# Moving the combination of 14 token tiles, and their ternary product, into the first eight attention units of a two-layer transformer kernel

## What was changed

The combination stage keeps tiles 0 to 17. Tiles 18 to 31 (`NC + m`, m from 0 to 13) are combined in the attention: two of them in each of units 0 to 6, with their ternary product as four quarter fills (8 matmuls of 256 columns) each in rounds 24 to 31 of the unit behind. Their halves of 512 columns are scaled and added by GpSimd, the second expert row and the statistics are VectorE's, the square roots are made by ScalarE from a logarithm and an exponential, GpSimd writes the normalised tile, and it is turned in two fills ("x"). The four weight stagings stand closer together. The load of `wo_b` and of the bias goes from the start of the attention to unit 8, and its buffer elsewhere; the new buffers share the room of `xr`, `xo` and `fbx`, whose first use is behind unit 8's start.

```diff
+NC = 18
 # combination: every range(NT) becomes range(NC); stagings:
-        if n in (10, 18, 26):
-            sp_weights(K, e, (n - 2) // 8)
+        if n in (5, 9, 13):
+            sp_weights(K, e, (n - 1) // 4)
...
-        if j % 4 == 3:
-            act_weights(K, e, j // 4)
+        if j % 2 == 1:
+            act_weights(K, e, j // 2)
 # rounds():
+        if u < 7:
+            for at, (m, h) in zip((24, 25, 27, 28), itertools.product(range(2 * u, 2 * u + 2), range(2))):
+                R[first + at].append(("x", NC + m, h))
+        if 1 <= u < 8:
+            for at, (m, q) in zip(range(24, 32), itertools.product(range(2 * u - 2, 2 * u), range(4))):
+                R[first + at].insert(0, ("f", NC + m, q))
 # GpSimd, in units 0 to 6:
+    def gather(m):
+        for i in range(2):
+            e.indirect_dma_start(out=K.cy[:, m % 2, i, :], out_offset=None, in_=K.yd[:, :], ...)
+    def first(m, half):
+        e.tensor_scalar(out=K.cu[:, c], in0=K.cy[:, m % 2, 0, c], scalar1=K.g0[...], scalar2=K.nb[...], op0=ALU.mult, op1=ALU.add)
+    def residual(m, half):
+        o = e.tensor_tensor(out=K.cX[:, m % 4, c], in0=K.cX[:, m % 4, c], in1=K.cu[:, c], op=ALU.add)
+    def normed(m, half):
+        o = e.tensor_scalar(out=K.cxr[:, m % 2, c], in0=K.cX[:, m % 4, c], scalar1=K.cinv[...], scalar2=K.cnb[...],
+                            op0=ALU.mult, op1=ALU.add)
+    def merging(u, at):
+        if at == 4: first(a, 0)
+        elif at == 5: first(a, 1); residual(a, 0)
+        elif at == 6: residual(a, 1)
+        elif at == 7: first(b, 0)
+        elif at == 8: first(b, 1); residual(b, 0)
+        elif at == 9: residual(b, 1)
+        elif at in (18, 19): normed(a, at - 18)
+        elif at == 20: normed(b, 0); normed(b, 1)
+        elif at == 30 and u < 6:
+            e.wait_ge(K.c_cb, 2 * u + 2)
+            gather(a + 2); gather(b + 2)
 # VectorE:
+        if at in (8, 9): second(a, at - 8)
+        elif at == 10: e.drain(); stats(a, 0); stats(a, 1)
+        elif at in (12, 13): second(b, at - 12)
+        elif at == 14: e.drain(); stats(b, 0); stats(b, 1); moments(u)
+        elif at == 17: scales(u)
 # evictions of the new fills:
+            e.tensor_copy(out=K.xn[:, 4 * h:4 * h + 4, tok(n)], in_=bank...)
+            e.scalar_tensor_tensor(out=x, in0=bank, scalar=K.csf[...], in1=x, op0=ALU.mult, op1=ALU.add)
 # ScalarE, ahead of exponential 32 of units 0 to 6:
+    def roots(j):
+        e.wait_ge(K.c_mv, j + 1)
+        e.activation(out=K.cln[:], in_=K.cva[:, j % 2, :], func=AF.Ln).then_inc(K.c_ln, 1)
+        e.wait_ge(K.c_ln, j + 1)
+        e.activation(out=K.csd[:, j % 2, :], in_=K.cln[:], func=AF.Exp, scale=0.5).then_inc(K.c_sd, 1)
```

More of the change, by code:

```diff
@@ L30, with had @@
 YR = 4
+NC = 18
+def had(j, k):
+    return len(range(j, NC, k))
 def sems(nc, st, names):
@@ L196, in alloc @@
         p = lambda n, s, dt: tile(s2, "left", n, s, dt)
+        p("wo_b", [128, G, 1024], BF16)
         p("sqs", [128, 4, 256], BF16)
@@ L206, in alloc @@
         p("va", [128, 2, 16, 2, 2, 66], BF16)
-        p("wo_b", [128, G, 1024], BF16)
         p("sexp", [128, 4, 1024], BF16)
@@ L211, in alloc @@
         p("oh", [128, 2, 512], BF16)
[L212 to L216, removed]
+        with contextlib.ExitStack() as s3:
+            r = lambda n, s, dt: tile(s3, "left", n, s, dt)
+            r("xr", [128, 4, 512], F32)
+            r("xo", [128, 4, 512], F32)
+            r("fbx", [128, 1024], F32)
+        with contextlib.ExitStack() as s3:
+            r = lambda n, s, dt: tile(s3, "left", n, s, dt)
+            r("cy", [128, 2, 2, 1024], BF16)
+            r("cX", [128, 4, 1024], F32)
+            r("cu", [128, 1024], F32)
+            r("cxr", [128, 2, 1024], BF16)
+            r("c7", [128, 2, 12], F32)
+            r("cmv", [128, 2, 2, 2], F32)
+            r("cva", [128, 2, 4], F32)
+            r("cln", [128, 4], F32)
+            r("csd", [128, 2, 4], F32)
+            r("cinv", [128, 2, 4], F32)
+            r("csf", [128, 2, 2], F32)
+            r("cnb", [128, 2, 2], F32)
+        p("gap", [128, 8560], F32)
         p("wqk_b", [128, 2, G, 256], BF16)
@@ L226, in alloc @@
     D.update(sems(nc, st, "wst_in w_qk w_v w_o o_one v_one ohl_in p_fill v_fill p_sim a_ex p_av v_att o_sq o_xb fbx_in v_prod a_lnc a_cb"))
+    D.update(sems(nc, st, "c_u c_cb c_mv c_ln c_sd c_sp c_xr"))
     for n, k in (("x_in", XR), ("xn_st", 4), ("x1_st", XR), ("ws_in", 2),
@@ L229, in alloc @@
                  ("y_in", YR), ("res_in", YR), ("xf_st", 8),
-                 ("kx_sw", 2), ("qx_sw", 2), ("oh_st", 4), ("xo_st", 4)):
+                 ("kx_sw", 2), ("qx_sw", 2), ("oh_st", 4), ("xo_st", 4), ("cy_in", 2), ("cx_in", 4)):
         D[n] = [st.enter_context(nc.semaphore(f"{n}{j}")) for j in range(k)]
@@ L815, in pool_combine @@
 def pool_combine(K, e):
-    for n in range(NT):
+    for n in range(NC):
         if n >= YR:
@@ L835, in sp_combine @@
     sp_weights(K, e, 0)
-    for n in range(NT):
-        if n + YR < NT:
+    for n in range(NC):
+        if n + YR < NC:
             e.wait_ge(K.v_cb, n + 1)
             load(n + YR)
-        if n in (10, 18, 26):
-            sp_weights(K, e, (n - 2) // 8)
+        if n in (5, 9, 13):
+            sp_weights(K, e, (n - 1) // 4)
         if n >= 3:
             store(n - 3)
-    for n in range(NT - 3, NT):
+    for n in range(NC - 3, NC):
         store(n)
@@ L859, in act_combine @@
     first(0)
-    for j in range(NT // 2):
+    for j in range(NC // 2):
         two = slice(2 * j, 2 * j + 2)
-        if j + 1 < NT // 2:
+        if j + 1 < NC // 2:
             first(j + 1)
@@ L938, in dve_combine @@
         scales(j)
-    ternary(NT // 2 - 2)
-    ternary(NT // 2 - 1)
+    ternary(NC // 2 - 2)
+    ternary(NC // 2 - 1)
 NU = 16
@@ L991, in rounds @@
         R[k], outs = outs[:room] + R[k], outs[room:]
-    assert len(outs) == 6
+    assert len(outs) == 6 and max(map(len, R)) == 2
     return R
@@ L1099, in pool_attn @@
     e.memset(K.va[:, :, :, :, :, 64:66], 1.0).then_inc(K.o_one, 1)
-    e.dma_start(out=K.wo_b[:], in_=K.wout.rearrange("(kg p) m -> p kg m", p=128)).then_inc(K.w_o, 16)
+    def gather(m):
+        for i in range(2):
+            e.indirect_dma_start(out=K.cy[:, m % 2, i, :], out_offset=None, in_=K.yd[:, :],
+                                 in_offset=bass.IndirectOffsetOnAxis(ap=K.posi[:, i, NC + m:NC + m + 1], axis=0)).then_inc(K.cy_in[m % 2], 16)
+    def first(m, half):
+        n = NC + m
+        c = slice(512 * half, 512 * half + 512)
+        if half == 0:
+            e.wait_ge(K.cy_in[m % 2], 32 * (m // 2 + 1))
+        e.tensor_scalar(out=K.cu[:, c], in0=K.cy[:, m % 2, 0, c], scalar1=K.g0[:, n:n + 1], scalar2=K.nb[:, n:n + 1], op0=ALU.mult, op1=ALU.add)
+        if half == 1:
+            e.drain()
+    def residual(m, half):
+        c = slice(512 * half, 512 * half + 512)
+        if half == 0:
+            e.wait_ge(K.cx_in[m % 4], 16 * (m // 4 + 1))
+        o = e.tensor_tensor(out=K.cX[:, m % 4, c], in0=K.cX[:, m % 4, c], in1=K.cu[:, c], op=ALU.add)
+        if half == 1:
+            o.then_inc(K.c_u, 1)
+            e.drain()
+    def normed(m, half):
+        c = slice(512 * half, 512 * half + 512)
+        if half == 0:
+            e.wait_ge(K.c_sp, m // 2 + 1)
+            if m >= 2:
+                e.wait_ge(K.p_fill, NFILL["x", NC + m - 2, 1] + 1)
+        o = e.tensor_scalar(out=K.cxr[:, m % 2, c], in0=K.cX[:, m % 4, c], scalar1=K.cinv[:, m // 2 % 2, 2 + m % 2:3 + m % 2], scalar2=K.cnb[:, m // 2 % 2, m % 2:m % 2 + 1],
+                            op0=ALU.mult, op1=ALU.add)
+        if half == 1:
+            o.then_inc(K.c_xr, 1)
+    def merging(u, at):
+        a, b = 2 * u, 2 * u + 1
+        if at == 4:
+            first(a, 0)
+        elif at == 5:
+            first(a, 1)
+            residual(a, 0)
+        elif at == 6:
+            residual(a, 1)
+        elif at == 7:
+            first(b, 0)
+        elif at == 8:
+            first(b, 1)
+            residual(b, 0)
+        elif at == 9:
+            residual(b, 1)
+        elif at in (18, 19):
+            normed(a, at - 18)
+        elif at == 20:
+            normed(b, 0)
+            normed(b, 1)
+        elif at == 30 and u < 6:
+            e.wait_ge(K.c_cb, 2 * u + 2)
+            gather(a + 2)
+            gather(b + 2)
     def biased(fills):
@@ L1105, in biased @@
                 i = NOUT[f[0:4]]
-                e.wait_ge(K.res_in[i % 4], 16 * (NT // YR + i // 4 + 1))
+                e.wait_ge(K.res_in[i % 4], 16 * (had(i % 4, YR) + i // 4 + 1))
                 x = K.xr[:, i % 4, :]
@@ L1126, in pool_attn @@
             biased(ROUND[k + 3])
-        if k == 4:
+        if k == 0:
+            for j in range(8):
+                e.wait_ge(K.xf_st[j], 16 * had(j, 8))
+            gather(0)
+            gather(1)
+        if u < 7:
+            merging(u, at)
+        if k == 8 * 32 + 2:
+            e.wait_ge(K.p_fill, NFILL["f", NT - 1, 3] + 1)
```

(96 more changed lines are left out.)

## The program it belongs to

```python
# layer 0: residual, four-head gated product, shared and routed experts (top 2 of 16)
xn = _layernorm(x)
x = x + _L0_attn_ref(xn, ...) + _L0_ffn_ref(xn, ...)      # ffn ends: return u + routed + shared
# layer 1
xn = _layernorm(x)
x = x + _L1_attn_ref(xn, gamma, w_qkv, w_out) + _L1_ffn_ref(xn, weight, alpha, bias)

# _L1_attn_ref: x/norm(x)*32*(gamma+1) @ w_qkv, 16 heads of 64, softmax over 2048 keys, @ w_out
# _L1_ffn_ref:  ternary weights of -1, 0, 1 (threshold 0.7*mean|w|)
out = einsum('bsd,od->bso', input, w_ternary * alpha) + bias
```

## Where the time went without the edit

| what | value |
|---|---|
| time, median of 3 runs | 2416.02 us (2414.66 to 2424.16) |
| profiled execution | 2417.18 us, span of the slowest core 2415.6 us |
| spans of the 8 cores | 2396.7 to 2415.6 us |
| busy over the span | PE 85%, ACT 63%, DVE 38%, POOL 28% |
| 1043.73 to 1247.88 us, the combination | 204.15 us: DVE busy 169.97, PE 141.17, ACT 125.45, POOL 65.80; DMA share 0.82, 265 GB/s; granted clock 0.89 |
| 1320 to 1820 us, in units 0 to 7 | 500 us: ACT busy 493.14, PE 462.69, DVE 161.98, POOL 115.83; DMA share 0.18 |
| 1820 to 2220 us, in units 8 to 13 | 400 us: ACT busy 387.87, PE 390.15, DVE 150.85, POOL 117.50; DMA share 0.25 |

### Its profile

One profiled execution on the slowest core, in us unless ns is written; L12 is line 12 of the kernel. 1 busy time (PEld: TensorE's weight loads), 2 busy tenths in 40 slices (PEclk: granted clock), 3 DMA queues, 4 the chain that ended last, 5 costly groups with the idle time before them and its releaser, 6 DMA issues.

```text
span 2415.6 us, 55238 instructions; the slowest of 8 cores (2396.7 to 2415.6 us)
## 1 busy us (share of the span) xinstructions
PE 2044.3 (85%) x20483; PEld 1267.6 (52%) x20578; DVE 922.6 (38%) x2028; ACT 1520.4 (63%) x1610; POOL 681.6 (28%) x767
## 2 busy tenths in 40 slices
PE   0225999999758999847789999999999999999999
PEld 0223444444324445423357666666666666666667
DVE  3325443344312321159873333333333333333323
ACT  1543343433112222247638999999999999999984
POOL 2431112111134444333322212222222323222224
PEclk9998999999979999979899999999999999999999
DMA  9666789999697676769961212111211332221236
GB/s 200 220 220 110 110 159 155 155 149 165 147 298 227 191 251 184 203 202 305 282 190 57 61 45 63 35 52 37 63 44 52 87 89 80 89 62 46 77 111 201
DMA packets 148799, 330.47 MB, mean 137 GB/s; under 512 B 25766, under 2 KB 74918, under 8 KB 144700
## 3 DMA queue, kind: packets, MB, share of 16 engines
q0 software_dynamic: 36368, 125.46, 25.9%
q1 hardware_dynamic: 100652, 180.50, 24.3%
q10 hardware_dynamic: 11520, 20.98, 2.4%
HBM read 397.08 MB, written 117.51 MB: 213 GB/s over the span
## 4 chain that ended last, share of the span: by engine, by line
PE 70%; DMA 12%; DVE 6%; ACT 5%; issue 4%; DVEq 3%; SPq 1%; POOL 0%; ACTq 0%; POOLq 0%
PE pbH L1257 11%; PE pbH L1216 11%; PE pbH L1271 9%; PE pbH L762 9%; PE pbH L1233 5%; DMA wsl<-wb,widx 5%; PE pbH L602 5%; PE pbH L1242 5%; PE pbH L572 5%; PE pbH L613 5%; DMA xt<-x 4%; ACT sexp L1324 3%; PE pbH L617 2%; DVE x1r L909 1%; PE pbH L1220 1%
## 5 line engine op out<-in xcount | busy, mean ns | idle before, releaser
L1324 ACT ACTIVATE sexp<-pbH,ebs 128x1024 bf16<-128x1024 f32 x1024 | 1063.6, 1126 | 46.6 <-PE pbH L1257 33.9
L1271 PE MATMUL pbH<-va,sexp 128*128 128x65 bf16 x8192 | 339.7, 193 | 32.8 <-DVE att L1396 22.4
L1271 PEld LDWEIGHTS pbH<-va,sexp 128*128 128x128 bf16 x8192 | 312.6, 97 | 63.7 <-issue 52.9
L1257 PE MATMUL pbH<-qx,kx 64*128 64x512 bf16 x2048 | 321.4, 382 | 19.5 <-ACT sexp L1324 18.3
L762 PE MATMUL pbH<-wsl,xgT 128*128 128x512 bf16 x1242 | 297.4, 390 | 46.4 <-DMA wsl<-wb,widx 43.2
L775 ACT CAST yb<-pbH 128x1024 bf16<-128x1024 f32 x80 | 81.0, 1012 | 329.4 <-PE pbH L762 329.4
L1216 PE MATMUL pbH<-xn,wqk_b 128*128 128x256 bf16 x2048 | 265.0, 273 | 3.4 <-SPq L237 2.2
L1216 PEld LDWEIGHTS pbH<-xn,wqk_b 128*128 128x128 bf16 x2048 | 181.7, 97 | 125.3 <-issue 106.8
L762 PEld LDWEIGHTS pbH<-wsl,xgT 128*128 128x128 bf16 x1280 | 124.2, 100 | 187.2 <-issue 61.5
L1119 POOL TENSOR_TENSOR sqs<-kx 128x256 bf16<-128x256 bf16 x128 | 78.3, 612 | 480.3 <-DVE kx L1343 473.7
L670 ACT ACTIVATE sg<-pbH 128x1024 bf16<-128x1024 f32 x64 | 65.5, 1023 | 178.1 <-PE pbH L602 178.1
(11 more groups left out here) (201 smaller groups left out, 2670.3 us busy)
## 6 DMA issues: line engine op xcount, KB each, us to landing
xt<-x SPq DMA_DIRECT2D x64, 512.0 KB, 7.4
wb<-Wr POOLq DMA_DIRECT2D x16, 2048.0 KB, 21.4
yd<-yb ACTq DMA_DIRECT2D x80, 256.0 KB, 2.5
x1d<-xt SPq DMA_DIRECT2D x32, 512.0 KB, 17.3
x1p<-x1d SPq DMA_DIRECT2D x32, 512.0 KB, 7.5
x1f<-x1r SPq DMA_DIRECT2D x32, 512.0 KB, 6.5
xr<-x1f SPq DMA_DIRECT2D x64, 256.0 KB, 3.8
out<-xo SPq DMA_DIRECT2D x64, 256.0 KB, 2.5
```

The lines of the kernel that those rows point to most:

```text
L1257: m = e.matmul(out=K.pb[2 * (t % 3) + half][:], lhsT=K.kx[rows, u % 2, lay, jb * 128:(jb + 1) * 128], rhs=K.qx[rows, u % 2, lay, c * TC:(c ...
L1271: m = e.matmul(out=K.pb[6][:, i * 66:i * 66 + 65], lhsT=K.sexp[:, t % 4, half * 512 + i * 128:half * 512 + (i + 1) * 128], rhs=K.va[:, (u ...
L1324: e.activation(out=K.sexp[:, t % 4, :], in_=K.pbH[t % 3][:, 0:1024], func=AF.Exp, bias=K.ebs[:, u % 2, 4 * h + c:4 * h + c + 1]).then_inc( ...
```

## Forecast, written ahead of the run

Combination bound by VectorE's pace when loads are in time, early attention units by ScalarE; 2416 - 73 (combination) + 30 (attention) = 2373 us, 8 in 10 between 2350 and 2396 us.

## On the chip

The edit saved 0.85% of the run time.

The changed kernel takes 0.9915 of the time before (95% interval 0.9893 to 0.9937). Its profiled execution took 2400.06 us (before 2417.18 us), with a span of 2398.5 us on the slowest core, core 4. By that ratio 2416.02 us become about 2395.5 us. I had predicted 2373 us.

A forecast was written before the change was run, and what follows sets the result against it.

The forecast's parts named there:

- The step that failed: Attention, seven units: 3 us a unit for new fills and ScalarE instructions, 1 to 2 us for stalls, about 30 us.
- the stalls: Attention: GpSimd's operations crowd rounds 4 to 9, delaying squares and statistics fills; VectorE's rounds 10 and 14 overrun; 1 to 2 us a unit.
- My way to the other side: Attention: GpSimd's and VectorE's in-order queues hold TensorE's single fill bank, 11 us or more a unit; 2420 us; slower 0.02.
- What the combination gives back: Combination stage: 14 fewer tiles at 5.57 us give 78 us, both load waits stay, more crowding; 70 to 75 us off.
- The fills: Attention: quarter fills in rounds 24 to 31 cost 1.6 us a unit, like eight output fills; four transposing fills 1 us.
- ScalarE's roots: Attention units: two small ScalarE instructions with a wait between them, about 0.6 us a unit.
- GpSimd's half-tile operations: Attention: twelve operations near 1.27 us each crowd rounds 4 to 9, delaying the squares and thus the statistics fills.

## Review

### Why the prediction was wrong

The direction was right and the size was not: I said 2373 us, a fall of 43 us, with 2350 to 2396 us as the range. The ratio of 0.9915 is a fall of about 20.5 us, to 2395.5 us, at the very edge of the range. The main cause of the missing half is a cost that I had not seen at all: on one of the two dies the completions of TensorE's work come 3 to 8 us late when GpSimd issues its four gathers of expert rows in a row during the attention (two rows for each of two tiles; a gather is a load of scattered rows through a list of indices). I call such a delay a hold; the profile puts the wait behind it down to a releaser called "remote", as nothing on the core ended just then. On core 4 of the profiled execution the attention took 1180.3 us. With plain loads of the same bytes at the same places, on another chip, it took 1145.2 us on core 4, and 1145.0 to 1145.8 us on all eight cores. So 35 us of the 62.6 us by which core 4's attention grew are the gathers' price. The time of the program is that of the slowest core, so one slow die is enough: in the same execution the four cores of the other die had ended after 2343.6 to 2365.4 us, and core 4 after 2398.5 us.

- **The step that failed: the attention grows by about 30 us, 3 us a unit for the new work and 1 to 2 us for stalls.** No term of that sum was for the gathers. I read the stalls from the queues of GpSimd and VectorE alone and did not look for anything that reaches TensorE. On core 4 units 1 to 5 took 76.4 to 78.7 us, 5 to 7 us over the other die, and unit 6, which issues no gathers, took 71.4 us on both. My way to the other side was that moved work holds up TensorE's fill bank for 11 us or more a unit, which would have cost the whole gain. Core 4's units 1 to 5 grew by 8.7 to 11.1 us, but not by that mechanism.
- **The rest of that step was good.** On the die without holds units 2 to 6 mostly took 71.4 to 71.8 us against 67.6 to 67.9 us, 3.8 us each, and the attention grew by 31 to 36 us. With plain loads in place of the gathers it grew by 27.5 us. That the sum came out so close is in part luck, as its parts did not.
- **What the combination gives back: 70 to 75 us said, 79.2 us measured on core 4, 70 to 79 us over all cores.** I took the pace of 5.57 us a tile, 78 us for 14 tiles, and kept two waits of 12 us for loads plus some crowding. The pace held (a pair still takes 11.1 us). The load waits vanished, and ScalarE's casts of the attention's weights came into the chain three times in place of once, 1.8 to 2.9 us each.
- **The fills: 1.6 us a unit for the quarter fills and 1 us for the transposing ones.** I took the first from the output fills of later units; the second rested on no row. Alone, in unit 7, the quarter fills made the unit only 0.6 us longer. Beside the transposing fills, leaving out seven of their eight matmuls gave back up to 1.8 us. The transposing fills were not measured by themselves.
- **ScalarE's roots: 0.6 us a unit, also from no row.** The two instructions stand at a point where VectorE's statistics are not finished, and ScalarE idles about 2.1 us each time. With the roots two rounds later that wait was gone and a unit took 70.4 instead of 71.4 us: 1.0 us. Part of the rest came back as ScalarE's waits for TensorE: 8.1 us over units 1 to 6 on an undisturbed core of the changed kernel, 10.6 to 12.4 us on two with the roots moved.
- **GpSimd's half-tile operations: twelve of 1.27 us in rounds 4 to 9.** The code has eight of them in these rounds and four in rounds 18 to 20. The adds took 1.48 us and the scalings 0.77 us.
- **The slower clock behind a hold is an effect.** The granted clock was 1.00 through the hold and fell to 0.52, the 1.2 GHz level, only after TensorE had had little to do for 3 us. The rival, that the denser load on TensorE itself causes holds and clock, was tested: with seven eighths of the ternary product left out ScalarE still waited 18.4 us in seven holds on one core. With the later gathers left out no hold was left and the attention took 1147.9 to 1151.8 us on all cores. The Trainium skill, "TensorE: Matmul & The Clock Gate", part 1, also tells of a current limiter that takes a whole die to 13/16 of the clock; the granted clock in the profiled executions knew only the full and the half level, so this is not it.

Two things that I had overlooked bear on this. First, the cost was to be seen in the kernel before. Ahead of the combination, in the expert blocks, GpSimd issues eight or more indirect loads back to back, and on core 3 VectorE's wait for TensorE at 670 us had no releaser on its core. That execution has this row (waited for: us in total, times, longest):

```profile
DVE xgT L789 <- remote: 4.4, 1, 4.4
```

Second, such "remote" waits ahead of the attention stand in all eight profiled executions, and each time on cores of one die alone. Where the attention has holds, it is the same die; it is cores 0 to 3 in all four executions on one chip and cores 4 to 7 in both on another. The traces of that die also hold fewer records of landed DMAs than those of the other (in the kernel before 13,206 to 13,678 a core against 14,936 to 14,990). So one die seems more prone than the other whatever the kernel, and the change put gathers where that costs time. Whether the lost records and the late completions have one cause no run tells.

What stays open: what inside the chip delays the completions, whether the indirect form, the scattered rows or the longer issue matters, and what makes one die prone to it. Issued one at a time, four to a unit, the gathers held nothing up on any core (attention 1161.6 to 1166.4 us), but delayed other work of GpSimd, and the ratio of 0.9916 was no better than the changed kernel's 0.9918 on the same chip.

### What to carry to other kernels

When work moves into a stage that another engine fills to 95%, also price the DMA issues that come with it, and look at every core, before the change too: here half of the expected gain was lost on one die, and the slowest core decides. Gathers from GpSimd that had shown no late completion in the combination, which VectorE bounds, cost core 4 5 to 7 us a group in the attention, which ScalarE and TensorE bound, and up to 11 us on one core of another chip. Plain loads there held nothing up. And a wait that a trace shows at one instruction need not come back in full when that instruction moves: of 2.1 us, 1.0 did.

### What the runs showed of the hardware that was not expected

- Late completions: TensorE's records go on, but the semaphores that tell of them move 3 to 8 us late, and the profile calls the releaser "remote". In the attention it came with groups of four indirect loads about 1.26 us apart, on one die, and neither with plain loads nor with single gathers. In the expert blocks it came beside rows of eight and more indirect loads, in every kernel run here, the one before the change too, and on some cores also in layer 0 behind four in a row.
- The first group of gathers, in round 3 of unit 0, costs every core something: with it alone unit 0 took 81.2 to 84.4 us, and with plain loads 78.6 to 80.1 us. This is GpSimd's order and no hold. The squares for the statistics stand behind four issues, and TensorE waits for them (changed kernel, core 0, 1175 to 1215 us):

```profile
PE pbH L1335 <- POOL sqs L1205: 3.3, 1, 3.3
```

- The clock can fall in a unit with less work on TensorE: with seven eighths of the ternary product left out, unit 6 took 71.1 us on seven cores, with one fall of the granted clock to half in it, and 69.6 us on the one core without a fall. With the whole product unit 6 had no fall on any core and took 71.4 us.
